# Sums over d by halving additions, one s buffer, and x rows transposed in the other half of a tile

## The chip, the cores and the metric

One core of a Trainium2 chip runs the kernel. The metric is the time of one execution on the device in microseconds; of several runs the median counts. PE is the matmul engine, DVE the vector engine, ACT the scalar engine, POOL the GpSimd engine and SP the engine that here only issues DMAs.

## What is computed

A recommender's interaction tower. For each of 2048 samples 39 embeddings of 16 numbers are gathered from 39 tables; two layers multiply embeddings pairwise and mix the products; the sums over the 16 dimensions d go with 16 dense features through a small head.

```python
e = stack([tbl_0[ids[:, 0]], ..., tbl_38[ids[:, 38]]], axis=1)      # (2048, 39, 16)
def cin_layer(h, h0, W, b):
    z = einsum('bhd,bmd->bhmd', h, h0).reshape(B, -1, 16)
    return relu(einsum('oc,bcd->bod', W, z) + b[None, :, None])
y0 = cin_layer(e, e, W0, b0)                                        # 128 outputs
next_hidden, direct0 = y0[:, :64, :], y0[:, 64:, :]
direct1 = cin_layer(next_hidden, e, W1, b1)                         # 128 outputs
z = sum(concatenate([direct0, direct1], axis=1), axis=-1)           # over d
h = concatenate([z, dense_ctx], axis=1)
h = maximum(h @ W_top1 + b_top1, 0); h = maximum(h @ W_top2 + b_top2, 0)
y = h @ W_top3
```

## The kernel before

The 2048 samples are 16 tiles of 128. A tile is worked in two halves of eight d each, h = 0 and h = 1, so that a half has 1024 columns (`COLS`, d by sample). Layer 0 (`L0`) of a half forms four units of products of x rows on DVE (three with 2048 columns, one with 1024); layer 1 (`L1`) forms ten units of 2048 columns from s rows (x again, in another layout) and t rows (the hidden outputs of layer 0). A unit is formed by L701. One unit of layer 0 and four of layer 1 are split in two parts: ACT rounds the unit to a high part (L570), DVE subtracts it to get the low part (L741), and PE multiplies both (L429). The other units are plain and go to PE at full width (L418). Units lie in a ring of four slots (`unit_ring`), highs and lows in rings of two; a slot is free again when PE has used a plain unit or DVE has made the low of a split one.

The order is the same on all engines: layer 0 of half 0 of tile 0 (`PROLOGUE`), and then for each tile i layer 0 of half 1 (`L0_ODD`), layer 1 of half 0 (`L1_EVEN`), layer 0 of half 0 of tile i + 1 (`L0_EVEN`), layer 1 of half 1 (`L1_ODD`). The last tile has no `L0_EVEN`; its second layer 1 is `L1_LAST`. Layer 0 sums into one PSUM tile, layer 1 into another; ACT evacuates each when it is complete (L583, L588), and PE waits for that before it sums there again. DVE then sums over d with reductions (L780): eight columns for the first half, and for the second eight and the sum of the first, two reductions for each layer and tile. They stand behind the second and third step of a layer 1.

How x gets there: POOL gathers the embeddings of a tile with 39 indirect DMAs (L387), with one load of indices ahead of each tile (L400), into one of two `emb` buffers. PE transposes them (L410) in five instructions, ACT copies the result to `x_stage` (L557, L559), SP writes it to DRAM (`x_rows`, L320) and loads it in the layouts for layer 0 (`x_tiles`, L334) and layer 1 (`s_tiles`, L341). The hidden outputs go to DRAM (L345) and come back as `t_tiles` (L350). PE transposes x of tile i + 1 between `L0_ODD` and `L1_EVEN` of tile i, and it waits there in its order for the gather. SP issues in a fixed order too, and whatever it waits for holds what stands behind. The `s_tiles` have a buffer for each half, the `x_tiles` one for both.

After the last tile the head runs: three matmul layers for four blocks of 512 samples.

Of the kernel before, what the change touches and what calls it, by code (L numbers as in the profile page):

```python
# [39 lines left out]
P = 128  # L40
# [46 lines left out]
AHEAD = 1  # L87

# [68 lines left out]
def interaction_kernel(nc, *, dense_t, ids, tables, w0_plain, w0_split, b0, w1_plain, w1_split, b1,  # L157
                       wt1, bt1, wt2, bt2, wt3, ident, out):
    with ExitStack() as ctx:
# [18 lines left out]
        x_tiles = sb("x_tiles", [P0, NX, COLS])  # L178
        s_tiles = sb("s_tiles", [P, HALVES, RX, COLS])
# [19 lines left out]
        feat_b = sb("feat_b", [P, B])  # L199
        wt3_sb = sb("wt3_sb", [P, M2])  # L200
# [8 lines left out]
        w1_split_in = l1_cols[:, 0:len(SPLIT1) * OUT]  # L209
# [4 lines left out]
        wt1_sb = s_tiles[:, 0, 0, :].rearrange("p (a c) -> p a c", c=HID1)  # L214
        wt2_sb = s_tiles[:, 0, 1, :].rearrange("p (a c) -> p a c", c=HID2)
# [36 lines left out]
        s_loaded = [[sem(f"s_loaded{h}_{k}") for k in range(RX)] for h in range(HALVES)]  # L252
# [54 lines left out]
        def _(sp):  # L307
# [6 lines left out]
            def write_x(i):  # L314

                sp.wait_ge(x_staged, i + 1)

                def write(line, first, count, lines=P):
                    to = x_dram[i, line:line + (count - 1) * P + lines].rearrange("(t p) b -> p t b", p=lines)
                    sp.dma_start(to, x_stage[0:lines, first:first + count, :]).then_inc(x_written, 16)  # L320

                for copy in range(2):
                    write(copy * XD, 0, PIECES - 1)
                    write(copy * XD + (PIECES - 1) * P, PIECES - 1, 1, LAST_PIECE)
                write(2 * XD, 0, TAIL_PIECES)
# [616 lines left out]
```

## Time and profile before

| | before |
|---|---|
| median of 3 runs | 1587.52 us (1583.36 to 1589.44) |
| profiled execution | 1585.52 us, its span 1583.7 us |
| mean granted TensorE clock | 0.995 of 2.4 GHz |
| busy: PE, DVE, POOL, ACT | 1468.9, 1430.1, 1158.2, 394.1 us |
| moved by DMA | 257.54 MB, 163 GB/s over the span |

The first 75 us are the first gather and the first loads; from about 123 to 1528 us the tiles run one behind the other; the head takes the rest. A row of the timeline gives the start, the duration, engine, line and operation, and in brackets how long the engine stood before it and what ended that.

### The profile page before, as it was taken

Reading aid. Unit: us, or ns where it says so; the run is one execution under the profiler, and the core shown is the slowest. Engines: PE = TensorE matmul, PEld = TensorE weight load, DVE = VectorE, ACT = ScalarE, POOL = GpSimd, SP = SyncE. Lnnn points to the kernel's source line nnn. Section 1 sums busy time; section 2 is a strip of 40 time slices with the busy share of each in tenths; the row PEclk is TensorE's granted clock in tenths of the full one; section 3 lists DMA queues with packets and bytes.
Section 4 is the critical chain, followed back from the end, with each engine's and each line's share of the span. In section 5 each row is a group of like instructions: output and inputs, shape, how many; then the busy total and the mean of one; then the engine's idle time right before and its main releaser. Section 6 shows DMA issues by size and latency. Waiting matters only on the chain.

```text
span 1583.7 us, 13928 instructions
## 1 busy us (share of the span) xinstructions
PE 1468.9 (93%) x4320; PEld 804.6 (51%) x4320; DVE 1430.1 (90%) x707; ACT 394.1 (25%) x309; POOL 1158.2 (73%) x643
## 2 busy tenths in 40 slices
PE   0069999999999999999999999999999999999999
PEld 0035555555555555555555555555555455555565
DVE  1068999999999999999999999999999999999972
ACT  0012222222222222222212222222212222222244
POOL 7788888888888888888888888888888888100000
PEclk9989999999999999999999999999999999999999
DMA  2588758676787758776787868676777768666300
GB/s 66 112 213 211 174 152 194 164 182 160 200 190 180 190 148 193 171 171 162 198 191 183 186 158 194 162 179 165 186 190 180 190 144 191 161 165 169 80 0 1
DMA packets 112522, 257.54 MB, mean 163 GB/s; under 512 B 19691, under 2 KB 54224, under 8 KB 112485
## 3 DMA queue, kind: packets, MB, share of 16 engines
q1 hardware_dynamic: 92054, 251.84, 63.6%
q0 software_dynamic: 20448, 5.45, 3.7%
q8 instruction: 10, 0.16, 0.0%
q14 instruction: 10, 0.08, 0.0%
HBM read 236.50 MB, written 20.72 MB: 162 GB/s over the span
## 4 chain that ended last, share of the span: by engine, by line
DVE 27%; PE 26%; DMA 20%; issue 15%; SPq 8%; POOL 2%; ACT 1%; DVEq 0%; ACTq 0%; POOLq 0%
DVE unit_ring L701 23%; PE ps L418 17%; DMA x_tiles<-x_rows 11%; DMA x_rows<-x_stage 6%; PE ps L429 5%; SPq L334 3%; SPq L320 3%; DMA y_rows<-l_out 2%; POOL emb L387 2%; SPq L350 2%; DVE low_ring L741 2%; DVE l_out L780 2%; ACT l_out L583 1%; PE ps L492 1%; PE ps L493 0%
## 5 line engine op out<-in xcount | busy, mean ns | idle before, releaser
L387 POOL DMA_INDIRECT emb<-in_tbl,ids_ring x624 | 1148.9, 1841 | 190.2 <-issue 190.2
L418 PE MATMUL ps<-unit_ring,w_sb 128*128 128x512 f32 (+1 forms) x2304 | 1029.5, 598 | 46.5 <-DVE unit_ring L701 43.3
L701 DVE TENSOR_TENSOR unit_ring<-s_tiles,t_tiles 128x2048 f32<-128x2048 f32 x320 | 717.1, 2285 | 12.8 <-PE ps L418 7.8
L418 PEld LDWEIGHTS ps<-unit_ring,w_sb 128*128 128x128 f32 (+1 forms) x2304 | 432.5, 191 | 558.1 <-issue 490.6
L570 ACT ACTIVATE high_ring<-unit_ring 128x2048 fp32r<-128x2048 f32 (+1 forms) x160 | 279.0, 1744 | 869.3 <-DVE unit_ring L701 869.1
L741 DVE TENSOR_TENSOR low_ring<-unit_ring,high_ring 128x2048 fp32r<-128x2048 f32 (+1 forms) x160 | 331.4, 2071 | 2.5 <-ACT high_ring L570 2.5
L701 DVE TENSOR_TENSOR unit_ring<-x_tiles 117x2048 f32<-117x2048 f32 (+1 forms) x128 | 252.9, 2020 | 87.4 <-DMA x_tiles<-x_rows 87.1
L429 PE MATMUL ps<-high_ring,w_high 128*128 128x512 f32 (+1 forms) x576 | 243.2, 503 | 0.0
L429 PE MATMUL ps<-high_ring,w_low 128*128 128x512 f32 (+1 forms) x576 | 179.3, 393 | 0.0
L429 PE MATMUL ps<-low_ring,w_high 128*128 128x512 f32 (+1 forms) x576 | 177.9, 390 | 0.0
L429 PEld LDWEIGHTS ps<-high_ring,w_high 128*128 128x128 f32 (+1 forms) x576 | 109.1, 189 | 86.8 <-issue 76.4
L429 PEld LDWEIGHTS ps<-low_ring,w_high 128*128 128x128 f32 (+1 forms) x576 | 108.2, 188 | 24.3
L429 PEld LDWEIGHTS ps<-high_ring,w_low 128*128 128x128 f32 (+1 forms) x576 | 108.2, 188 | 23.9
L588 ACT ACTIVATE l_out<-ps,b_sb 128x1024 f32<-128x1024 f32 x32 | 35.6, 1113 | 216.6 <-PE ps L429 216.6
L410 PE MATMUL ps_x<-ident_sb,emb 128*128 128x128 f32 (+1 forms) x80 | 12.5, 291 | 64.3 <-DMA emb<-in_tbl,ids_ring 54.8
L780 DVE TENSOR_REDUCE l_out<-l_out 64x128 f32<-64x1024 f32 (+1 forms) x32 | 61.1, 1910 | 0.5
L410 PEld LDWEIGHTS ps_x<-ident_sb,emb 128*128 128x128 f32 (+1 forms) x80 | 10.2, 148 | 66.5 <-issue 64.7
L583 ACT ACTIVATE l_out<-ps,b_sb 128x1024 f32<-128x1024 f32 x32 | 35.5, 1108 | 18.1 <-PE ps L429 18.1
L780 DVE TENSOR_REDUCE feat_a<-l_out 128x1152 f32 (+1 forms) x16 | 34.1, 2130 | 3.5 <-ACT l_out L588 3.5
L780 DVE TENSOR_REDUCE feat_b<-l_out 64x1152 f32 (+1 forms) x16 | 33.9, 2120 | 0.5
L832 DVE TENSOR_TENSOR low_ring<-unit_ring,high_ring 128x512 fp32r<-128x512 f32 x16 | 11.0, 691 | 24.2 <-ACT high_ring L664 24.2
L557 ACT ACTIVATE x_stage<-ps_x 128x512 f32<-128x512 f32 x16 | 9.4, 590 | 47.2 <-PE ps_x L410 47.2
(40 smaller groups left out, 184.8 us busy)
## 6 DMA issues: line engine op xcount, KB each, us to landing
s_tiles<-x_rows SPq DMA_DIRECT2D x160, 512.0 KB, 16.1
x_tiles<-x_rows SPq DMA_DIRECT2D x160, 468.0 KB
t_tiles<-y_rows SPq DMA_DIRECT2D x128, 512.0 KB, 7.7
emb<-in_tbl,ids_ring POOLq DMA_INDIRECT x624, 7.1
x_rows<-x_stage SPq DMA_DIRECT2D x32, 256.0 KB, 7.9
y_rows<-l_out SPq DMA_DIRECT2D x32, 256.0 KB, 3.0
x_rows<-x_stage SPq DMA_DIRECT2D x16, 128.0 KB, 7.1
x_rows<-x_stage SPq DMA_DIRECT2D x32, 56.0 KB, 7.6
```

The lines of the kernel that those rows point to most:

```text
L320: sp.dma_start(to, x_stage[0:lines, first:first + count, :]).then_inc(x_written, 16)
L334: sp.dma_start(x_tiles[:, j, :], x_view(i, h, j)).then_inc(x_loaded[j], 16)
L350: sp.dma_start(t_tiles[:, h, j, :], t_view(i, h, j)).then_inc(t_loaded[h][j], 16)
L387: nc.gpsimd.indirect_dma_start(out=emb[i % EMBS][:, f * D:(f + 1) * D], out_offset=None, in_=tables[f], in_offset=bass.IndirectOffsetOnAxi ...
L418: mm = nc.tensor.matmul(acc[:, cols], weights[:, order.index(pair), :], unit_ring[0:rows, slot, n, cols], start=(first and n == 0), stop=( ...
L429: mm = nc.tensor.matmul(acc[:, cols], weights[:, order.index(pair), :], ring[0:rows, slot, n, cols], start=False, stop=(last and n == len( ...
L570: nc.scalar.activation(high_ring[0:rows, (turn.splits + order) % NSPLIT, 0:len(unit), :], unit_ring[0:rows, (turn.units + formed - 1) % NU ...
L583: nc.scalar.activation(l0_cols, ps_0[:], ACT.Relu, bias=b0_sb[:]).then_inc(l0_evacuated, 1)
L588: nc.scalar.activation(l1_cols, ps_1[:], ACT.Relu, bias=b1_sb[:]).then_inc(l1_evacuated, 1)
L701: nc.vector.tensor_tensor(out[:, 0:len(unit), :], operand(left, [a for a, _ in unit]), operand(right, [b for _, b in unit]), ALU.mult).the ...
L741: nc.vector.tensor_tensor(low_ring[0:rows, slot, part, :], whole, high_ring[0:rows, slot, part, :].bitcast(F32), ALU.subtract).then_inc(lo ...
L780: nc.vector.tensor_reduce(result, rows.rearrange("p d b -> p b d"), AX_X, ALU.add).then_inc(done, 1)
```

## The change

Three edits. The reductions over d become additions: ACT puts the two halves of `direct0` (64 rows each) on the 128 rows of one tile and both halves of `direct1` side by side, and DVE adds halves of the columns, `sum0` in three levels and `sum1` in four, all of them in `L1_EVEN`, for `direct0` of this tile and `direct1` of the one before. ACT evacuates layer 0 in two instructions, hidden rows and direct rows. At the end ACT moves 64 rows of sums and DVE adds them once (`join_sums0`). The s rows have one buffer for both halves; a piece is loaded when the layer 1 before has used it. The x rows of tile i + 2 are transposed between `L0_EVEN` and `L1_ODD` of tile i, staged and written there, and SP's order is rewritten to suit.

```diff
+LEVELS0, LEVELS1 = 3, 4
...
-        x_tiles = sb("x_tiles", [P0, NX, COLS])
-        s_tiles = sb("s_tiles", [P, HALVES, RX, COLS])
+        head_tiles = sb("x_tiles", [P, NX, COLS])
+        x_tiles = head_tiles[0:P0]
+        s_tiles = sb("s_tiles", [P, RX, COLS])
...
+        hidden = sb("hidden", [H1, COLS])
+        direct0 = sb("direct0", [P, COLS])
+        direct1 = sb("direct1", [P, HALVES, COLS])
...
-            return bass.AP(rows.tensor, rows.offset + k * (D * P) + h * COLS,
+            return bass.AP(rows.tensor, rows.offset + (F + k) * (D * P) + h * COLS,
...
+            def load_s(i, h, done=None, turn=None):
+                views = [s_view(i, h, k) for k in range(RX)]
                 for k in range(RX):
                     if turn is not None:
-                        sp.wait_ge(units_formed, turn.units + 2 * (k + 1))
-                    sp.dma_start(s_tiles[:, h, k, :], s_view(i, h, k)).then_inc(s_loaded[h][k], 16)
+                        sp.wait_ge(units_formed, before(done, turn).units + 2 * (k + 1))
+                    sp.dma_start(s_tiles[:, k, :], views[k]).then_inc(s_loaded[k], 16)
...
-            load_s(0, 1)
+            write_x(1)
+            load_x(1, 0, before(0, L1_EVEN).units)
             write_y(0, 1)
             load_t(0, 1)
-            with sp.Fori(0, TILES - 1) as i:
-                write_x(i + 1)
-                load_x(i + 1, 0, before(i, L1_EVEN).units)
-                load_s(i + 1, 0, before(i, L1_EVEN))
+            load_s(0, 1, 0, L1_EVEN)
+            def tile(i, next_rows):
                 write_y(i + 1, 0)
                 load_t(i + 1, 0)
+                if next_rows:
+                    write_x(i + 2)
                 load_x(i + 1, 1, before(i, L1_ODD).units)
-                load_s(i + 1, 1, before(i, L1_ODD))
+                load_s(i + 1, 0, i, L1_ODD)
                 write_y(i + 1, 1)
                 load_t(i + 1, 1)
-            sp.wait_ge(units_formed, before(TILES - 1, L1_LAST).units)
+                if next_rows:
+                    load_x(i + 2, 0, before(i + 1, L1_EVEN).units)
+                load_s(i + 1, 1, i + 1, L1_EVEN)
+            with sp.Fori(0, TILES - 2) as i:
+                tile(i, True)
+            tile(TILES - 2, False)
...
-                pe.wait_ge(x_staged, i + 1)
-                pe.wait_ge(next_gathered, count)
-                transpose_x(next_rows)
...
+            def next_x(i, n, count):
+                pe.wait_ge(x_staged, i)
+                pe.wait_ge(gathered[n], count)
+                transpose_x(emb[n])
+            layer0_odd(0)
+            next_x(1, 1, 16 * F)
+            layer1_even(0)
+            layer0_even(0)
+            next_x(2, 0, 2 * (16 * F))
+            layer1_odd(0)
+            with pe.Fori(0, (TILES - EMBS) // EMBS - 1) as turn:
...
+                    i = turn * EMBS + (n + 1)
+                    layer0_odd(i)
+                    layer1_even(i)
+                    layer0_even(i)
+                    next_x(i + 2, (n + 3) % EMBS, (turn + (n + 3) // EMBS + 1) * (16 * F))
+                    layer1_odd(i)
...
-            def evacuate0(i, turn):
+            def evacuate0(i, turn, tile, h):
+                if not (isinstance(tile, int) and tile == 0):
+                    if h == 0:
+                        act.wait_ge(y_written[1], tile * 16)
+                    else:
+                        act.wait_ge(y_written[0], (tile + 1) * 16)
+                elif h == 1:
+                    act.wait_ge(y_written[0], 16)
                 act.wait_ge(splits_used, before(i, turn).splits + C0.splits)
-                nc.scalar.activation(l0_cols, ps_0[:], ACT.Relu, bias=b0_sb[:]).then_inc(l0_evacuated, 1)
-            def evacuate1(i, turn):
+                nc.scalar.activation(hidden[:], ps_0[0:H1, :], ACT.Relu, bias=b0_sb[0:H1]).then_inc(hidden_ready, 1)
+                if h == 0 and not (isinstance(tile, int) and tile == 0):
+                    act.wait_ge(sums0, tile * LEVELS0)
+                nc.scalar.activation(direct0[h * H1:(h + 1) * H1, :], ps_0[H1:P, :],
+                                     ACT.Relu, bias=b0_sb[H1:P]).then_inc(l0_evacuated, 1)
+            def evacuate1(i, turn, h):
                 act.wait_ge(splits_used, before(i, turn).splits + C1.splits)
-                nc.scalar.activation(l1_cols, ps_1[:], ACT.Relu, bias=b1_sb[:]).then_inc(l1_evacuated, 1)
+                if h == 0 and not (isinstance(i, int) and i == 0):
+                    act.wait_ge(sums1, i * LEVELS1)
+                nc.scalar.activation(direct1[:, h, :], ps_1[:],
+                                     ACT.Relu, bias=b1_sb[:]).then_inc(l1_evacuated, 1)
...
+            def next_x(i):
+                act.wait_ge(x_written, i * (16 * X_WRITES))
+                stage_x(i)
+            def tile(i, first=False, next_rows=True):
                 highs0(i, L0_ODD)
                 highs1(i, L1_EVEN, slice(0, AHEAD))
-                act.wait_ge(y_written[0], (i + 1) * 16)
-                act.wait_ge(reduced0, i * HALVES + 2)
-                evacuate0(i, L0_ODD)
-                act.wait_ge(x_written, (i + 1) * (16 * X_WRITES))
-                stage_x(i + 1)
+                evacuate0(i, L0_ODD, i, 1)
+                if first:
+                    next_x(1)
                 highs1(i, L1_EVEN, slice(AHEAD, None))
-                act.wait_ge(reduced1, i * HALVES + 1)
-                evacuate1(i, L1_EVEN)
+                evacuate1(i, L1_EVEN, 0)
                 highs0(i, L0_EVEN)
                 highs1(i, L1_ODD, slice(0, AHEAD))
-                act.wait_ge(y_written[1], (i + 1) * 16)
-                act.wait_ge(reduced0, i * HALVES + 3)
-                evacuate0(i, L0_EVEN)
+                evacuate0(i, L0_EVEN, i + 1, 0)
+                if next_rows:
+                    next_x(i + 2)
                 highs1(i, L1_ODD, slice(AHEAD, None))
-                act.wait_ge(reduced1, i * HALVES + 2)
-                evacuate1(i, L1_ODD)
-            tile(0)
-            with act.Fori(1, TILES - 1) as i:
+                evacuate1(i, L1_ODD, 1)
...
+            act.wait_ge(sums0, TILES * LEVELS0)
+            nc.scalar.activation(feat_b[H1:P, :], direct0_sums[0:H1, :], ACT.Copy).then_inc(sums0_moved, 1)
             highs1(i, L1_LAST, slice(None))
...
-            def reduce_dims(rows, result, i, h, done):
-                if h == 0:
-                    dve.wait_ge(done, i * HALVES + 1)
-                    rows, result = rows[:, 0:DH, :], rows[:, DH, :]
+            def sum0(i, level):
+                if level == 0:
+                    dve.wait_ge(l0_evacuated, i * HALVES + 2)
                 else:
-                    dve.wait_ge(done, i * HALVES + 2)
-                nc.vector.tensor_reduce(result, rows.rearrange("p d b -> p b d"), AX_X, ALU.add).then_inc(done, 1)
-            def reduce0(i, h):
-                dve.wait_ge(l0_evacuated, i * HALVES + h + 1)
-                reduce_dims(l0_out[H1:P], feat_b[H1:P, bass.ds(i * P, P)], i, h, reduced0)
-            def reduce1(i, h):
-                dve.wait_ge(l1_evacuated, i * HALVES + h + 2)
-                reduce_dims(l1_out[:], feat_a[:, bass.ds(i * P, P)], i, h, reduced1)
+                    dve.wait_ge(sums0, i * LEVELS0 + level)
+                n = COLS >> (level + 1)
+                out = direct0[:, 0:n] if level < LEVELS0 - 1 else direct0_sums[:, bass.ds(i * P, P)]
+                nc.vector.tensor_tensor(out, direct0[:, 0:n], direct0[:, n:2 * n], ALU.add).then_inc(sums0, 1)
+            def sum1(i, level):
+                if level == 0:
+                    dve.wait_ge(l1_evacuated, i * HALVES + 3)
+                    pair = direct1
+                else:
+                    dve.wait_ge(sums1, i * LEVELS1 + level)
+                    pair = direct1[:, 0, 0:2 * (COLS >> level)].rearrange("p (a c) -> p a c", a=2)
+                out = pair[:, 0, :] if level < LEVELS1 - 1 else feat_a[:, bass.ds(i * P, P)]
+                nc.vector.tensor_tensor(out, pair[:, 0, :], pair[:, 1, :], ALU.add).then_inc(sums1, 1)
+            def sums_of(before_last, last):
+                ones = [[lambda level=level: sum1(before_last, level)] if before_last is not None else []
+                        for level in range(LEVELS1)]
+                zeros = [[]] + [[lambda level=level: sum0(last, level)] for level in range(LEVELS0)]
+                return [one + zero for one, zero in zip(ones, zeros)]
+            def join_sums0():
+                dve.wait_ge(sums0_moved, 1)
+                nc.vector.tensor_tensor(feat_b[H1:P, :], feat_b[H1:P, :], direct0_sums[H1:P, :],
+                                        ALU.add).then_inc(feat_b_ready, 1)
...
-            reduce0(0, 0)
-            layer1(0, L1_EVEN, 0, (lambda: reduce0(0, 1),))
+            layer1(0, L1_EVEN, 0, sums_of(None, 0))
             layer0(0, L0_EVEN, 1, 0)
-            layer1(0, L1_ODD, 1, (lambda: reduce1(0, 0), lambda: reduce0(1, 0)))
+            layer1(0, L1_ODD, 1)
             with dve.Fori(1, TILES - 1) as i:
                 layer0(i, L0_ODD, i, 1)
-                layer1(i, L1_EVEN, 0, (lambda: reduce1(i - 1, 1), lambda: reduce0(i, 1)))
+                layer1(i, L1_EVEN, 0, sums_of(i - 1, i))
                 layer0(i, L0_EVEN, i + 1, 0)
-                layer1(i, L1_ODD, 1, (lambda: reduce1(i, 0), lambda: reduce0(i + 1, 0)))
+                layer1(i, L1_ODD, 1)
             i = TILES - 1
             layer0(i, L0_ODD, i, 1)
-            layer1(i, L1_EVEN, 0, (lambda: reduce1(i - 1, 1), lambda: reduce0(i, 1)))
-            layer1(i, L1_LAST, 1, (lambda: reduce1(i, 0),), previous=STEPS1)
+            layer1(i, L1_EVEN, 0, sums_of(i - 1, i))
+            layer1(i, L1_LAST, 1, ((), (), (join_sums0,)), previous=STEPS1)
...
-            reduce1(i, 1)
+            for level in range(LEVELS1):
+                sum1(i, level)
```

PE, tile 0: the passage from the end of `L1_EVEN` over `L0_EVEN` (twelve and three groups of two) into `L1_ODD`, first before:

```order
L429 MATMUL ps<-high_ring,w_low 128x512 x2
L429 MATMUL ps<-low_ring,w_high 128x512 x2
L418 MATMUL ps<-unit_ring,w_sb 128x512 x12
L429 MATMUL ps<-high_ring,w_high 128x512 x2
L429 MATMUL ps<-high_ring,w_low 128x512 x2
L429 MATMUL ps<-low_ring,w_high 128x512 x2
L418 MATMUL ps<-unit_ring,w_sb 128x512 x8
```

and now (L438 and L449 are the old L418 and L429, L430 the old L410):

```order
L449 MATMUL ps<-high_ring,w_low 128x512 x2
L449 MATMUL ps<-low_ring,w_high 128x512 x2
L438 MATMUL ps<-unit_ring,w_sb 128x512 x12
L449 MATMUL ps<-high_ring,w_high 128x512 x2
L449 MATMUL ps<-high_ring,w_low 128x512 x2
L449 MATMUL ps<-low_ring,w_high 128x512 x2
L430 MATMUL ps_x<-ident_sb,emb 128x128 x4
L430 MATMUL ps_x<-ident_sb,emb 112x128
L438 MATMUL ps<-unit_ring,w_sb 128x512 x8
```

The five transpositions of x of tile 2 now stand between `L0_EVEN` and `L1_ODD` of tile 0; before, they stood behind `L0_ODD` of tile 1.

DVE, in the loop: from the first low of `L1_EVEN` (`L741`) to its second (`feat_a` and `feat_b` hold the sums), before:

```order
L741 TENSOR_TENSOR low_ring<-unit_ring,high_ring 128x2048
L788 ISA
L779 REGISTER_ALU
L780 ISA
L780 TENSOR_REDUCE feat_a<-l_out 128x128
L719 REGISTER_ALU
L701 TENSOR_TENSOR unit_ring<-s_tiles,t_tiles 128x2048
L719 REGISTER_ALU
L701 TENSOR_TENSOR unit_ring<-s_tiles,t_tiles 128x2048
L740 REGISTER_ALU
L741 TENSOR_TENSOR low_ring<-unit_ring,high_ring 128x2048
```

and now (L793 is the old L741, L753 the old L701; L843 is `sum1`, L832 `sum0`):

```order
L793 TENSOR_TENSOR low_ring<-unit_ring,high_ring 128x2048
L837 ISA
L843 TENSOR_TENSOR direct<-direct 128x1024
L771 REGISTER_ALU
L753 TENSOR_TENSOR unit_ring<-s_tiles,t_tiles 128x2048
L771 REGISTER_ALU
L753 TENSOR_TENSOR unit_ring<-s_tiles,t_tiles 128x2048
L792 REGISTER_ALU
L793 TENSOR_TENSOR low_ring<-unit_ring,high_ring 128x2048
L840 ISA
L843 TENSOR_TENSOR direct<-direct 128x512
L832 TENSOR_TENSOR direct<-direct 128x512
```

Where a reduction stood, the first addition stands; the further ones follow behind the third to fifth step.

## Rows read from the trace of the kernel before

**Rows 1.** The page, section 1: busy time, share of the span, instructions.

```profile
PE 1468.9 (93%) x4320; PEld 804.6 (51%) x4320; DVE 1430.1 (90%) x707; ACT 394.1 (25%) x309; POOL 1158.2 (73%) x643
```

**Rows 2.** Timeline of PE: start, duration, engine, line, operation [idle before, releaser].

```profile
98.89 12.31 PE L418 MATMUL ps<-unit_ring,w_sb 117*128 117x512 f32 x24 [7.33 <-DVE unit_ring L701]
...
156.34 10.46 PE L418 MATMUL ps<-unit_ring,w_sb 117*128 117x512 f32 x24
...
168.03 7.03 PE L418 MATMUL ps<-unit_ring,w_sb 128*128 128x512 f32 x16
...
183.81 7.25 PE L418 MATMUL ps<-unit_ring,w_sb 128*128 128x512 f32 x16
...
211.95 0.71 PE L410 MATMUL ps_x<-ident_sb,emb 128*128 128x128 f32 x5
...
1495.41 7.13 PE L418 MATMUL ps<-unit_ring,w_sb 128*128 128x512 f32 x16 [1.26 <-ACT l_out L588]
...
1527.80 0.39 PE L492 MATMUL ps_x<-high_ring 128*128 128x512 f32 x1
```

**Rows 3.** Timeline of DVE: the first units of layer 0 in tiles 7 and 8.

```profile
729.80 7.82 DVE L701 TENSOR_TENSOR unit_ring<-x_tiles 117x2048 f32<-117x2048 f32 x4
...
779.08 3.42 DVE L701 TENSOR_TENSOR unit_ring<-x_tiles 117x1024 f32<-117x1024 f32 x2 [0.27 <-DMA x_tiles<-x_rows]
...
818.27 4.49 DVE L701 TENSOR_TENSOR unit_ring<-x_tiles 117x2048 f32<-117x2048 f32 x2
```

**Rows 4.** Timeline of POOL: the loads of indices behind gathers 2 and 13.

```profile
194.73 0.60 POOL L400 DMA_DIRECT2D ids_ring<-in_ids  x1
...
1173.32 0.61 POOL L400 DMA_DIRECT2D ids_ring<-in_ids  x1
```

**Rows 5.** Timeline of DVE and POOL from 701 to 708 us.

```profile
701.68 2.28 DVE L741 TENSOR_TENSOR low_ring<-unit_ring,high_ring 128x2048 fp32r<-128x2048 f32 x1
...
702.89 1.90 POOL L387 DMA_INDIRECT emb<-in_tbl,ids_ring  x1 [0.30 <-issue]
...
703.89 1.90 DVE L780 TENSOR_REDUCE l_out<-l_out 128x128 f32<-128x1024 f32 x1
...
705.09 0.94 POOL L387 DMA_INDIRECT emb<-in_tbl,ids_ring  x1 [0.30 <-issue]
...
705.71 4.48 DVE L701 TENSOR_TENSOR unit_ring<-s_tiles,t_tiles 128x2048 f32<-128x2048 f32 x2
...
706.34 2.47 POOL L387 DMA_INDIRECT emb<-in_tbl,ids_ring  x1 [0.30 <-issue]
```

**Rows 6.** Groups of instructions by line: count | busy us, mean ns | idle before.

```profile
L780 DVE TENSOR_REDUCE l_out<-l_out 64x128 f32<-64x1024 f32 (+1 forms) x32 | 61.1, 1910 | 0.5
...
L780 DVE TENSOR_REDUCE feat_b<-l_out 64x1152 f32 (+1 forms) x16 | 33.9, 2120 | 0.5
...
L832 DVE TENSOR_TENSOR low_ring<-unit_ring,high_ring 128x512 fp32r<-128x512 f32 x16 | 11.0, 691 | 24.2 <-ACT high_ring L664 24.2
...
L843 DVE TENSOR_TENSOR low_ring<-s_tiles,high_ring 128x1024 fp32r<-128x1024 f32 x1 | 1.2, 1217 | 0.0
```

**Rows 7.** The page, section 6: DMA issues, KB each, median us to landing.

```profile
s_tiles<-x_rows SPq DMA_DIRECT2D x160, 512.0 KB, 16.1
...
emb<-in_tbl,ids_ring POOLq DMA_INDIRECT x624, 7.1
```

**Rows 8.** Timeline of DVE and of POOL in `L1_ODD` of tile 0.

```profile
170.14 1.90 DVE L780 TENSOR_REDUCE l_out<-l_out 128x128 f32<-128x1024 f32 x1
...
172.58 2.47 POOL L387 DMA_INDIRECT emb<-in_tbl,ids_ring  x1 [0.30 <-issue]
```

**Rows 9.** Timeline of DVE: the longest single wait for an x tile between 200 and 1500 us.

```profile
1403.33 2.29 DVE L701 TENSOR_TENSOR unit_ring<-x_tiles 117x2048 f32<-117x2048 f32 x1 [2.23 <-DMA x_tiles<-x_rows]
```

More of the change, by code:

```diff
@@ L251, in interaction_kernel @@
         x_loaded = [sem(f"x_loaded{j}") for j in range(NX)]
-        s_loaded = [[sem(f"s_loaded{h}_{k}") for k in range(RX)] for h in range(HALVES)]
+        s_loaded = [sem(f"s_loaded{k}") for k in range(RX)]
         t_loaded = [[sem(f"t_loaded{h}_{j}") for j in range(RY)] for h in range(HALVES)]
@@ L314, in write_x, with to @@
             def write_x(i):
+                def to(line, count, lines=P):
+                    return x_dram[i, line:line + (count - 1) * P + lines].rearrange("(t p) b -> p t b", p=lines)
+                whole = [to(copy * XD, PIECES - 1) for copy in range(2)]
+                last = [to(copy * XD + (PIECES - 1) * P, 1, LAST_PIECE) for copy in range(2)]
+                tail = to(2 * XD, TAIL_PIECES)
                 sp.wait_ge(x_staged, i + 1)
-                def write(line, first, count, lines=P):
-                    to = x_dram[i, line:line + (count - 1) * P + lines].rearrange("(t p) b -> p t b", p=lines)
-                    sp.dma_start(to, x_stage[0:lines, first:first + count, :]).then_inc(x_written, 16)
                 for copy in range(2):
-                    write(copy * XD, 0, PIECES - 1)
-                    write(copy * XD + (PIECES - 1) * P, PIECES - 1, 1, LAST_PIECE)
-                write(2 * XD, 0, TAIL_PIECES)
+                    sp.dma_start(whole[copy], x_stage[:, 0:PIECES - 1, :]).then_inc(x_written, 16)
+                    sp.dma_start(last[copy], x_stage[0:LAST_PIECE, PIECES - 1:PIECES, :]).then_inc(x_written, 16)
+                sp.dma_start(tail, x_stage[:, 0:TAIL_PIECES, :]).then_inc(x_written, 16)
             def load_x(i, h, last_use=None):
                 written = i * (16 * X_WRITES) + 16 * X_WRITES
+                views = [x_view(i, h, j) for j in range(NX)]
                 if last_use is not None:
@@ L490, in three_passes @@
+            for i in range(TILES - 3, TILES - 1):
+                layer0_odd(i)
+                layer1_even(i)
+                layer0_even(i)
+                if i + 2 < TILES:
+                    next_x(i + 2, (i + 2) % EMBS, ((i + 2) // EMBS + 1) * (16 * F))
+                layer1_odd(i)
+            i = TILES - 1
+            layer0_odd(i)
+            layer1_even(i)
+            layer1_odd(i, L1_LAST)
             def three_passes(out, high, low, moving_high, moving_low, first, last):
@@ L744, in layer @@
                     if step >= REDUCE_AT and step - REDUCE_AT < len(between):
-                        between[step - REDUCE_AT]()
+                        for work in between[step - REDUCE_AT]:
+                            work()
             def layer0(i, turn, tile, h, previous=STEPS1):
@@ L766, in arrived @@
                         waited.update((("s", k), ("t", j)))
-                layer(STEPS1, P, s_tiles[:, h], t_tiles[:, h], before(i, turn), turn, previous,
+                layer(STEPS1, P, s_tiles, t_tiles[:, h], before(i, turn), turn, previous,
                       arrived, between)
-            def reduce_dims(rows, result, i, h, done):
-                if h == 0:
-                    dve.wait_ge(done, i * HALVES + 1)
-                    rows, result = rows[:, 0:DH, :], rows[:, DH, :]
-                else:
-                    dve.wait_ge(done, i * HALVES + 2)
-                nc.vector.tensor_reduce(result, rows.rearrange("p d b -> p b d"), AX_X, ALU.add).then_inc(done, 1)
```

71 lines of the change are left out of this document (31 added, 40 removed).

## The prediction

> **What bounds the kernel now.** I read the busy shares first [rows 1]: PE 93%, DVE 90%, POOL 73%. Three engines that full do not say which one sets the pace, so I went to the timeline of the middle of the run and worked out how long each needs for one tile of 128 samples.
>
> PE: a layer-0 pass begins at 156.34, and the layer-1 pass behind it at 168.03, so layer 0 takes 11.69 us. Half of a layer-1 pass runs from 168.03 to 183.81 without a gap, 15.78 us, so a pass takes 31.56. A tile is two of each and one transposition of x (0.71): 2 x (11.69 + 31.56) + 0.71 = 87.2 us [rows 2].
>
> DVE: its tile runs from 729.80 to 818.27, 88.47 us, with a wait for an x tile of 0.27 in the row shown. It works about 88.2 us a tile [rows 3].
>
> POOL: it issues 39 gathers a tile. The id load behind gather 2 goes out at 194.73, that behind gather 13 at 1173.32: 978.6 / 11 = 89.0 us a tile [rows 4].
>
> So the pace is DVE's, with PE 1 us under it, and POOL is in step with DVE. That last is the row to look at [rows 5]. A gather instruction that starts under a multiplication (702.89) takes 1.90 us, and it ends at 704.79, 0.90 after that multiplication gave way to the next instruction (703.89). The one that starts under a reduction (705.09) takes 0.94 and does not wait. The next (706.34) starts under a multiplication again, waits for the boundary between the two products of 705.71, at 707.9, and ends 0.9 behind it. So in back-to-back DVE work with two inputs from SBUF POOL gets one gather through per 2.2 us instruction, and only a reduction or an idle DVE lets it go at 0.94 + 0.30 = 1.25 us each.
>
> A rule of the Trainium skill bears on this. SBUF — State Buffer, section Who interferes with whom, says that a DVE instruction with two SBUF inputs contends with a GpSimd instruction that reads SBUF and that tensor_reduce on trn2 never does; the rows agree (1.90 against 0.94). The same place adds, as an inference, that tensor_tensor does not stall the writing of DMA descriptors; the 1.90 us row speaks against that here, where the gather also reads a list of indices. What would follow if the inference held is the third rival.
>
> **The change, part by part.**
>
> *Sums.* Per tile four reductions go. From the means, 2 x 1.91 + 2 x 2.12 = 8.06 us [rows 6]. In their place stand seven additions of 1024, 512, 256, 128 and 512, 256, 128 columns. The rows have 1024 at 1.217 and 512 at 0.691; the straight line through them gives 0.43 for 256 and 0.30 for 128, an estimate. Sum 1.22 + 0.69 + 0.43 + 0.30 + 0.69 + 0.43 + 0.30 = 4.06; each overlaps its neighbour by 0.08, as the multiplications do (705.71 to 707.9), so 3.5. DVE falls to 88.2 - 8.06 + 3.5 = 83.6 us a tile. Taken alone that puts PE's 87.2 last. But the reductions were where POOL ran free, and the additions have two inputs.
>
> *POOL's pace.* A tile has 34 full-length instructions with two inputs (26 products, 8 lows). They let 34 gathers through; the half-length ones and the sums are shorter than the 1.25 a gather needs, so I give them none. The missing 5 of 39 need DVE to be idle for 5 x 1.25 = 6.2 us. At PE's pace DVE idles 87.2 - 83.6 = 3.6 us, room for 2 or 3, so POOL falls behind. Its own pace is 83.6 + 6.2 = 89.8 us. That is the upper bound; the lower is 87.2, if the sums let as many through as the reductions did. I take 89.0, POOL's pace of before, the measured row nearest to it. So the gain in DVE work buys nothing: what is late next is the gather.
>
> *The transposition moves.* Before, x of tile i+2 is transposed behind the second layer 0 of tile i+1; now it stands one layer 1 and one layer 0 earlier, 31.56 + 11.69 = 43.3 us. In steady state before, the gather ends 211.95 - 194.73 = 17.2 us ahead of the transposition [rows 2, 4], and it lands 7.1 after issue [rows 7]: 10 us of slack. The new place asks for 43. So PE must wait once for about 33 us less what POOL gains while DVE stands. PE waits at that place in its own order, and behind the wait stand layer 1, ACT's copy of x, the highs behind that on ACT, and SP's writes of x with the loads of x and s behind them.
>
> Size of the first wait: PE reaches the place at 168.03. DVE can form four units of the next layer 1 and then has no ring slot: the fourth now starts where the reduction stood, at 170.14, and ends 2.2 later, 172.3. POOL begins the 30th gather of tile 2 at 172.58 [rows 8]. Ten at 1.25 make 12.5: 185.1, and the last, issued at 184, lands at 191 to 192. If POOL did not gain, it would be 194.73 + 7.1 = 201.8. I take 192, a wait of 24. After a wait of 7.33 us PE took 12.31 us for 24 matmuls that take 10.46 later [rows 2]; I add 1.9 for that: 194.
>
> *The x wait on DVE* (0.27 in the row) goes, since x is written half a tile earlier; while DVE has slack this is worth nothing. *One s buffer:* a piece is loaded once two units of the previous layer 1 have used it, and is needed when the next layer 1 begins its own two: a whole layer 1 and layer 0 less two units, some 37 us by the passes above. An s load lands 16.1 after its issue [rows 7]. Hidden, unless SP stands. *ACT* evacuates layer 0 in two instructions in place of one; PE needs that bank only a layer 1 later, 31 us, which hides it. In the tail an ACT copy and an addition stand ahead of the last layer 1's lows, and four sums replace one reduction; I allow 2.
>
> **The sum.** Transposition of x of tile 2 at 192 and its restart: 194. Thirteen tiles at 89.0: 1157. From x of tile 15 to the end of the last layer 1 PE has five layer 1 and three layer 0 passes and the transposition: 157.8 + 35.1 + 0.7 = 193.6. Plus the wait between the last two layer 1 passes, 1.26 [rows 2], and 2 of tail: 1547.9. Before, that point is 1527.80. That is +20. The profiled execution took 1585.52 (span 1583.7); 1585.5 + 20 = 1605.5, and I say 1605. The median of the three runs is 1587.52, the profiled execution 2 us under it, so I leave it there.
>
> With 89.8 a tile it is 1616, with 88 it is 1592.
>
> **Rivals.** *PE sets the pace* (chance 0.13). If the sums or DVE's waits let POOL through at 87.2, the thirteen tiles save 13 x 1.8 = 23 us: 1582, no change. For it: PE's 87.2 is the firmest number here. Against it: 34 boundaries for 39 gathers.
>
> *The gathers do not wait for DVE* (0.04). Then gather 2 takes 39 x 1.25 = 49 us, lies ready before 168.03, and PE runs through: 31 layer 1 and 29 layer 0 passes and 14 transpositions are 978.4 + 339.0 + 9.9 = 1327.3, plus 3.3, to end at 1498.6, 29 us before: 1556, faster. The 1.90 us of row 702.89 is against it [rows 5]. The Trainium skill's inference named above would give this.
>
> *Standing SP makes x late* (0.07). SP's loads of x for the other half now stand behind the writes of the next x, which wait for the transposition. By the rows they are back in time; if DVE then waits for x in each tile as in the worst row of before, 2.23 us [rows 9], thirteen tiles add 29: 1634.
>
> **How the numbers follow.** The forecast (0.76) covers 1588 to 1618. The range reaches to the PE case's centre on one side and to the uncompensated first wait, partly, on the other: 1582 to 1620. About 0.5% (8 us) is what a measurement of this kernel can tell from no change, so 1579.6 to 1595.4 counts as the same. Half of the PE case's spread under it gives, with the case of free gathers, 0.08 for faster; the rest of it and the low end of the forecast give 0.16 for the same; 0.76 for slower.
>
> **What would show it.** Right: PE's idle time ahead of the transposition, put down to the gather's DMA, about 24 us at tile 2 and some 20 to 25 more over the other tiles; gathers ending some 89 us apart, with many at 1.9 us and runs of 0.94 where DVE stands; DVE busy near 1360 us; POOL's last gather 7 us ahead of the last transposition. Wrong, towards the PE case: gathers under 88 us apart and PE without idle time after tile 2. Wrong altogether: no first wait at tile 2, or DVE waiting for s or x while PE is idle.

## The result and the profile after

The changed kernel takes 1597.62 us (median of five runs, 1596.29 to 1601.76) against 1585.95 us before (five runs as well): a ratio of 1.0078, interval 1.0063 to 1.0092. It is slower by 11.7 us where the forecast said some 20 (1605). The profiled execution has a span of 1595.8 us against 1583.7 before.

The page of the changed kernel, section 1 (busy us, share of the span, instructions) and section 4 (the chain that ended last, by engine), the first to be read beside [rows 1]:

```profile
PE 1465.7 (92%) x4320; PEld 811.3 (51%) x4320; DVE 1363.2 (85%) x756; ACT 432.6 (27%) x342; POOL 1137.9 (71%) x643
...
POOL 62%; PE 25%; issue 11%; DVE 2%; ACT 0%; DMA 0%; ACTq 0%; POOLq 0%
```

DVE lost 67 us of work and the kernel became slower. The chain tells why: before, it ran through DVE and through the loads of x, and POOL had 2% of it:

```profile
DVE 27%; PE 26%; DMA 20%; issue 15%; SPq 8%; POOL 2%; ACT 1%; DVEq 0%; ACTq 0%; POOLq 0%
```

Now 62% of it is POOL's gathers. Where PE stands for them is in its timeline (start, duration, engine, line, operation, [idle before, releaser]); `L430` is the transposition of x, and these are tiles 1, 2, 6, 7, 9, 13 and 15. They answer to the rows of `L410` and of the head in [rows 2]:

```profile
117.19 1.30 PE L430 MATMUL ps_x<-ident_sb,emb 128*128 128x128 f32 x5 [6.96 <-issue]
...
162.80 0.62 PE L449 MATMUL ps<-low_ring,w_high 117*128 117x512 f32 x2
186.18 1.30 PE L430 MATMUL ps_x<-ident_sb,emb 128*128 128x128 f32 x5 [22.76 <-issue]
187.27 8.40 PE L438 MATMUL ps<-unit_ring,w_sb 128*128 128x512 f32 x16
...
539.95 0.74 PE L430 MATMUL ps_x<-ident_sb,emb 128*128 128x128 f32 x5 [2.00 <-DMA emb<-in_tbl,ids_ring]
...
629.29 0.73 PE L430 MATMUL ps_x<-ident_sb,emb 128*128 128x128 f32 x5 [1.94 <-DMA emb<-in_tbl,ids_ring]
629.86 8.73 PE L438 MATMUL ps<-unit_ring,w_sb 128*128 128x512 f32 x16
...
807.75 1.25 PE L430 MATMUL ps_x<-ident_sb,emb 128*128 128x128 f32 x5 [2.17 <-DMA emb<-in_tbl,ids_ring]
...
1164.12 1.30 PE L430 MATMUL ps_x<-ident_sb,emb 128*128 128x128 f32 x5 [4.91 <-DMA emb<-in_tbl,ids_ring]
...
1341.28 0.71 PE L430 MATMUL ps_x<-ident_sb,emb 128*128 128x128 f32 x5
...
1539.53 0.39 PE L532 MATMUL ps_x<-high_ring 128*128 128x512 f32 x1
```

From tile 2 on there is one large wait of 22.76 us, at tile 2, and four small ones later, 11.0 us together. The large one is put down to "issue", which names no releaser. POOL's timeline of the same stretch shows it: the gathers in front of it, and the load of indices that stands behind the last gather of a tile, here of tiles 1, 2, 3, 6, 7, 8 and 13 (they answer to [rows 4, 8]):

```profile
115.69 0.60 POOL L420 DMA_DIRECT2D ids_ring<-in_ids  x1
...
166.57 1.89 POOL L407 DMA_INDIRECT emb<-in_tbl,ids_ring  x1 [0.30 <-issue]
168.76 0.94 POOL L407 DMA_INDIRECT emb<-in_tbl,ids_ring  x1 [0.30 <-issue]
...
183.75 0.94 POOL L407 DMA_INDIRECT emb<-in_tbl,ids_ring  x1 [0.30 <-issue]
184.69 0.60 POOL L420 DMA_DIRECT2D ids_ring<-in_ids  x1
...
268.28 0.59 POOL L420 DMA_DIRECT2D ids_ring<-in_ids  x1
...
538.46 0.61 POOL L420 DMA_DIRECT2D ids_ring<-in_ids  x1
...
627.86 0.61 POOL L420 DMA_DIRECT2D ids_ring<-in_ids  x1
...
710.99 0.59 POOL L420 DMA_DIRECT2D ids_ring<-in_ids  x1
...
1161.94 0.60 POOL L420 DMA_DIRECT2D ids_ring<-in_ids  x1
```

Gather 2 ends at 184.69 and PE starts 1.49 us later. From 168.76 to there every gather takes 0.94 us or 0.95. DVE's timeline says why: its fourth product begins at 165.37, and then it has no free slot in the ring, because PE stands:

```profile
165.37 2.28 DVE L753 TENSOR_TENSOR unit_ring<-s_tiles,t_tiles 128x2048 f32<-128x2048 f32 x1
192.34 2.29 DVE L753 TENSOR_TENSOR unit_ring<-s_tiles,t_tiles 128x2048 f32<-128x2048 f32 x1 [24.70 <-PE ps L438]
```

Where DVE works without a pause it is the other picture, as in [rows 5]: first DVE, then POOL, in the same few us.

```profile
454.78 2.29 DVE L753 TENSOR_TENSOR unit_ring<-s_tiles,t_tiles 128x2048 f32<-128x2048 f32 x1
456.98 2.29 DVE L793 TENSOR_TENSOR low_ring<-unit_ring,high_ring 128x2048 fp32r<-128x2048 f32 x1
```

```profile
453.78 1.89 POOL L407 DMA_INDIRECT emb<-in_tbl,ids_ring  x1 [0.30 <-issue]
455.98 1.90 POOL L407 DMA_INDIRECT emb<-in_tbl,ids_ring  x1 [0.30 <-issue]
458.19 1.90 POOL L407 DMA_INDIRECT emb<-in_tbl,ids_ring  x1 [0.30 <-issue]
```

One gather to each DVE instruction: the one that starts at 455.98 ends at 457.88, 0.90 after DVE goes from one instruction to the next at 456.98.

### The profile page after: what moved, and what is told of

Same layout as the page of the kernel before. It is cut to its first block, busy times and chain, and to the rows that moved or that the text cites. A ratio compares the mean times of both kernels' runs of the same rounds, so it can differ in the third digit from the quotient of the medians.

```text
span 1595.8 us, 13920 instructions
## 1 busy us (share of the span) xinstructions
PE 1465.7 (92%) x4320; PEld 811.3 (51%) x4320; DVE 1363.2 (85%) x756; ACT 432.6 (27%) x342; POOL 1137.9 (71%) x643
## 4 chain that ended last, share of the span: by engine, by line
POOL 62%; PE 25%; issue 11%; DVE 2%; ACT 0%; DMA 0%; ACTq 0%; POOLq 0%
POOL emb L407 62%; PE ps L438 15%; PE ps L449 6%; DVE unit_ring L753 1%; POOL ids_ring L420 1%; PE ps L532 1%; PE ps L533 0%; PE ps L570 0%; PE ps L534 0%; PE ps_x L533 0%; PE ps_x L532 0%; PE ps_x L534 0%; DVE low_ring L793 0%; DMA emb<-in_tbl,ids_ring 0%; PE ps_x L430 0%
## 5 line engine op out<-in xcount | busy, mean ns | idle before, releaser
L407 POOL DMA_INDIRECT emb<-in_tbl,ids_ring x624 | 1128.6, 1809 | 190.2 <-issue 190.2
L438 PE MATMUL ps<-unit_ring,w_sb 128*128 128x512 f32 (+1 forms) x2304 | 1030.0, 599 | 30.4 <-DVE unit_ring L753 29.0
L753 DVE TENSOR_TENSOR unit_ring<-s_tiles,t_tiles 128x2048 f32<-128x2048 f32 x320 | 721.7, 2288 | 74.8 <-PE ps L438 68.3
L438 PEld LDWEIGHTS ps<-unit_ring,w_sb 128*128 128x128 f32 (+1 forms) x2304 | 438.9, 192 | 530.7 <-issue 507.0
L793 DVE TENSOR_TENSOR low_ring<-unit_ring,high_ring 128x2048 fp32r<-128x2048 f32 (+1 forms) x160 | 331.7, 2073 | 18.1 <-ACT high_ring L610 18.1
L753 DVE TENSOR_TENSOR unit_ring<-x_tiles 117x2048 f32<-117x2048 f32 (+1 forms) x128 | 252.6, 2022 | 90.1 <-DMA x_tiles<-x_rows 76.6
L449 PE MATMUL ps<-high_ring,w_high 128*128 128x512 f32 (+1 forms) x576 | 243.0, 503 | 0.0
L449 PE MATMUL ps<-high_ring,w_low 128*128 128x512 f32 (+1 forms) x576 | 179.0, 392 | 0.0
L449 PE MATMUL ps<-low_ring,w_high 128*128 128x512 f32 (+1 forms) x576 | 177.7, 390 | 0.0
L449 PEld LDWEIGHTS ps<-high_ring,w_high 128*128 128x128 f32 (+1 forms) x576 | 108.9, 189 | 86.8 <-issue 76.5
L449 PEld LDWEIGHTS ps<-low_ring,w_high 128*128 128x128 f32 (+1 forms) x576 | 108.1, 188 | 24.2
L449 PEld LDWEIGHTS ps<-high_ring,w_low 128*128 128x128 f32 (+1 forms) x576 | 108.1, 188 | 23.9
L643 ACT ACTIVATE direct<-ps,b_sb 128x1024 f32<-128x1024 f32 x32 | 35.7, 1115 | 273.1 <-PE ps L449 273.1
L430 PE MATMUL ps_x<-ident_sb,emb 128*128 128x128 f32 (+1 forms) x80 | 14.3, 320 | 95.5 <-DMA emb<-in_tbl,ids_ring 65.7
L430 PEld LDWEIGHTS ps_x<-ident_sb,emb 128*128 128x128 f32 (+1 forms) x80 | 10.9, 162 | 99.1 <-issue 98.2
L630 ACT ACTIVATE hidden<-ps,b_sb 64x1024 f32<-64x1024 f32 x32 | 35.5, 1109 | 23.5 <-PE ps L449 23.4
L843 DVE TENSOR_TENSOR direct<-direct 128x1024 f32<-128x1024 f32 (+2 forms) x48 | 37.0, 772 | 3.2 <-ACT direct L643 3.2
L634 ACT ACTIVATE direct<-ps,b_sb 64x1024 f32<-64x1024 f32 x32 | 35.5, 1110 | 0.8
L832 DVE TENSOR_TENSOR direct<-direct 128x512 f32<-128x512 f32 (+1 forms) x32 | 17.6, 549 | 0.0
```

Of the source, the lines that this page charges most:

```text
L407: nc.gpsimd.indirect_dma_start(out=emb[i % EMBS][:, f * D:(f + 1) * D], out_offset=None, in_=tables[f], in_offset=bass.IndirectOffsetOnAxi ...
L430: last = nc.tensor.transpose(ps_x[0:lines, t * P:(t + 1) * P], rows[:, t * P:t * P + lines], ident_sb[:])
L438: mm = nc.tensor.matmul(acc[:, cols], weights[:, order.index(pair), :], unit_ring[0:rows, slot, n, cols], start=(first and n == 0), stop=( ...
L449: mm = nc.tensor.matmul(acc[:, cols], weights[:, order.index(pair), :], ring[0:rows, slot, n, cols], start=False, stop=(last and n == len( ...
L630: nc.scalar.activation(hidden[:], ps_0[0:H1, :], ACT.Relu, bias=b0_sb[0:H1]).then_inc(hidden_ready, 1)
L634: nc.scalar.activation(direct0[h * H1:(h + 1) * H1, :], ps_0[H1:P, :], ACT.Relu, bias=b0_sb[H1:P]).then_inc(l0_evacuated, 1)
```

## The experiments

### Which part of the change costs: three kernels

The change has three parts, and they can be had apart. The first kernel keeps the additions and the one s buffer and puts the transposition back to its old place. Its edit, against the changed kernel, on PE (SP's and ACT's order go back with it):

```diff
-            layer0_odd(0)
-            next_x(1, 1, 16 * F)
-            layer1_even(0)
-            layer0_even(0)
-            next_x(2, 0, 2 * (16 * F))
-            layer1_odd(0)
...
+            def tile(i, n, count):
                 layer0_odd(i)
+                next_x(i + 1, n, count)
                 layer1_even(i)
                 layer0_even(i)
...
                 layer1_odd(i)
```

> The changed kernel with its additions and its one s buffer, but x of tile i+1 transposed, staged and written where the kernel before does it, between L0_ODD and L1_EVEN of tile i. If the gather is the cause (theory 1): no first wait of 22.8 us at tile 2, PE at 87.2 us a tile until the 10 us of slack are used up, then POOL's pace of some 88.9: 1562 to 1569 us, faster than both. If the one s buffer and SP's order are the cause (theory 2): the loss stays, 1594 or more.

Measured: 1563.32 us (1551.30 to 1568.26), ratio to before 0.9836, interval 0.9784 to 0.9888. That is in theory 1's range. So two parts of the change gain 23 us, and the third takes 34 away. This kernel is faster than both. The two kinds of PE waits that matter in it (line waited for, what for, us in total, times, longest; the 53.8 and the 19.0 belong to the first tile, and every version has them):

```profile
PE ps_x L420 <- DMA emb<-in_tbl,ids_ring: 58.9, 2, 53.8
...
PE ps L428 <- DVE unit_ring L729: 31.1, 10, 19.0
```

A share of the chain tells whose work the end followed from, and not what that cost: in this kernel, too, most of the chain is POOL's.

```profile
POOL 69%; PE 17%; issue 12%; DVE 2%; ACT 0%; DMA 0%; ACTq 0%; POOLq 0%
```

The second kernel is the opposite: the kernel before, with its reductions and two s buffers, and the transposition moved, in PE's order as the change has it and with SP's and ACT's steps moved likewise:

```diff
-            tile(0, emb[1], gathered[1], 16 * F)
...
+            layer0_odd(0)
+            next_x(1, 1, 16 * F)
+            layer1_even(0)
+            layer0_even(0)
+            next_x(2, 0, 2 * (16 * F))
+            layer1_odd(0)
```

> The kernel before with its reductions and its two s buffers, but x transposed, staged and written half a tile earlier, with SP's order to suit. Theory 1: the first wait for the gather of tile 2 is there, some 23 us, and DVE has no slack to make up for it, so 1604 to 1618 us, slower than the changed kernel. Theory 2: x comes earlier and nothing else changes, 1580 to 1590 us.

Measured: 1600.55 us (1598.48 to 1602.47), ratio 1.0096, interval 1.0073 to 1.0119. The move alone costs 15 us here, and PE's timeline has the same wait at tile 2:

```profile
188.28 1.30 PE L419 MATMUL ps_x<-ident_sb,emb 128*128 128x128 f32 x5 [19.60 <-issue]
```

The direction is theory 1's; the time is 3 us below its range. The move did what it was made for: DVE's wait for x fell from 87.1 us in 33 times, before, to this (us, times, longest):

```profile
DVE unit_ring L737 <- DMA x_tiles<-x_rows: 69.2, 6, 55.3
```

18 us of x waits went, and little of that shows in the time: from tile 3 to tile 10 a tile takes (895.28 - 278.28) / 7 = 88.1 us from transposition to transposition, where it took (922.42 - 301.19) / 7 = 88.7 before, some 4 us in all, beside a first wait of 19.60.

The third kernel is the kernel before with one s buffer:

```diff
-        s_tiles = sb("s_tiles", [P, HALVES, RX, COLS])
+        s_tiles = sb("s_tiles", [P, RX, COLS])
...
-            load_s(0, 1)
...
-                load_s(i + 1, 0, before(i, L1_EVEN))
+                load_s(i, 1, before(i, L1_EVEN))
...
-                load_s(i + 1, 1, before(i, L1_ODD))
+                load_s(i + 1, 0, before(i, L1_ODD))
```

> The kernel before with one s buffer for both halves, nothing else of the change: a piece is loaded when the layer 1 before has used it. Theory 1: hidden, 1582 to 1590 us, as before, and DVE hardly waits for s. Theory 2: DVE waits for s in each half tile, 1592 to 1600 us.

Measured: 1579.15 us (1574.74 to 1586.89), ratio 0.9965, interval 0.9946 to 0.9984. It costs nothing; that it gains a little was not expected by either theory, and its cause stays open. (The weights of the head go into the place of the x tiles with this edit and are loaded one layer 1 earlier; the head takes 55.9 us in both traces.) From here to the first kernel it is some 16 us, which the additions bring in that place.

### Is it POOL's number of gathers: two doses, at the new place

The changed kernel, with 4 of the 39 gathers left out in every tile from tile 2 on (so the values of four tables are stale, and the output is another; the counts that PE waits for follow):

```diff
-                for f in range(F):
+                for f in range(F if i < EMBS else F - 4):
```

> The changed kernel, but from tile 2 on only 35 of the 39 features are gathered (the other four keep the rows of an earlier tile, so the output is not the reference's). Theory 1: the first wait is 5 us shorter (4 x 1.25) and the tiles go at PE's 87.2 us in place of 88.85, 21 us over 13 tiles: some 1571 us. Theory 2: gathers are not what is waited for, 1597 us as the changed kernel.

Measured: 1572.86 us (1572.45 to 1574.36), ratio 0.9921, interval 0.9899 to 0.9942, as theory 1 has it. The same with 2 left out:

```diff
-                for f in range(F):
+                for f in range(F if i < EMBS else F - 2):
```

> The changed kernel with 37 of the 39 gathers from tile 2 on; output differs. Theory 1 (the later of two paces sets the tile: POOL's pace, some 2.2 us for each gather that waits for the end of a DVE product, against TensorE's 87.2): 88.85 - 2 x 2.2 = 84.4 for POOL, so TensorE's 87.2 decides already, as with 35; only the first wait differs, by 2 x 1.25 = 2.5 us from the run with 35: 1575 to 1577 us. Theory 2 (each gather costs its share, whoever is late): half of what leaving out four gave, 1585 us.

Measured: 1575.95 us (1573.79 to 1577.05), ratio 0.9935, interval 0.9916 to 0.9954. The first two gathers are worth 21.7 us, the next two 3.1. That is a threshold and not a share per gather: with 37 PE's own pace decides already. The chain that ended last, with 35:

```profile
PE 90%; issue 3%; POOL 2%; DVE 2%; DMA 2%; SPq 0%; ACT 0%; ACTq 0%; POOLq 0%; DVEq 0%
```

POOL's 62% are gone, and what remains of the first wait stands in PE's timeline:

```profile
181.10 1.30 PE L430 MATMUL ps_x<-ident_sb,emb 128*128 128x128 f32 x5 [20.25 <-issue]
```

### The same dose at the old place

The first kernel (additions, one s buffer, old place), again with 4 gathers left out from tile 2 on; the edit is the line shown above.

> The additions and the one s buffer with the transposition in its old place, and 35 of the 39 gathers from tile 2 on; output differs. Theory 1 (what keeps that kernel from TensorE's own time is still POOL, whose two late gathers cost waits of 2.1 and 5.0 us and a restart each): about 7 to 10 us under it, 1553 to 1556 us. Theory 2 (the rest is DVE's waits for x tiles, 45 us in all after the first, or the moves of DVE and TensorE against each other): 1561 us or above.

Measured: 1553.7 us (1548.24 to 1560.35), ratio 0.9803, interval 0.9757 to 0.9849. Here PE has 91% of the chain and does not wait at any transposition from tile 2 on. So, with gathers that are never late in the steady state, the new place still costs 1572.86 - 1553.7 = 19 us, about the first wait of 20.25. With all gathers it costs 34.

### Is the debt paid once: tile 2 alone

The changed kernel with 30 of 39 gathers left out in tile 2 alone (PE's counts follow):

```diff
-                for f in range(F):
+                for f in range(F - 30 if i == 2 else F):
```

> The changed kernel with the last 30 of the 39 gathers left out in tile 2 alone; the rows of the tile before the previous one stay in their place, so the output differs. All other tiles gather all 39. Theory 1 (the place asks POOL for a lead of some 23 us once, and after that POOL's own pace is what PE follows): gather 2 ends some 49 us sooner than at 184.69, near 135, the wait of 22.8 us goes, and POOL's lead lasts for the rest of the run, so that TensorE goes at its 87.2 a tile: the x of tile 15 is transposed at about 163.4 + 13 x 87.2 = 1297 in place of 1341, and the time is about 1597.6 - 44 = 1553 us. Theory 2 (the pace of 88.85 belongs to the new order itself, and only the first wait is a matter of tile 2): 163.4 + 13 x 88.85 = 1318.5, 22.8 us less than the changed kernel, about 1575 us.

Measured: 1562.02 us (1553.69 to 1566.72), ratio 0.9832, interval 0.9789 to 0.9875. That lies between the two. The four runs spread from 1553.69 to 1566.72, and the trace is that of the slowest. 35.6 us went, far more than the first wait of 22.76, so theory 2 (a pace that belongs to the order) falls. But theory 1 wanted 44. PE's timeline shows no wait at tile 2, and then two late ones, at tiles 12 and 15:

```profile
163.69 0.71 PE L430 MATMUL ps_x<-ident_sb,emb 128*128 128x128 f32 x5
...
251.08 0.71 PE L430 MATMUL ps_x<-ident_sb,emb 128*128 128x128 f32 x5
...
1039.17 0.74 PE L430 MATMUL ps_x<-ident_sb,emb 128*128 128x128 f32 x5 [1.98 <-DMA emb<-in_tbl,ids_ring]
...
1307.59 1.30 PE L430 MATMUL ps_x<-ident_sb,emb 128*128 128x128 f32 x5 [4.89 <-issue]
```

POOL's loads of indices behind gathers 2, 3 and 12 of this kernel:

```profile
132.29 0.61 POOL L420 DMA_DIRECT2D ids_ring<-in_ids  x1
218.39 0.60 POOL L420 DMA_DIRECT2D ids_ring<-in_ids  x1
...
1037.73 0.59 POOL L420 DMA_DIRECT2D ids_ring<-in_ids  x1
```

Gather 2 ended 163.69 - 132.29 = 31.4 us ahead. From there to gather 12 PE does not stop for a gather, and POOL's pace from gather 3 on is (1037.73 - 218.39) / 9 = 91.0 us a tile, 3.8 behind PE's 87.2. Gather 3 ended 251.08 - 218.39 = 32.7 us ahead; 32.7 / 3.8 is 8.6 tiles, and the first late gather is that of tile 12, nine tiles on. Theory 1 had the mechanism right, and was wrong to let the lead last to the end.

## Why the prediction was right, and where its sizes were off

Direction and mechanism held. The sum, term by term, against the trace of the changed kernel:

| term | forecast | measured |
| --- | --- | --- |
| transposition of x of tile 2 begins | 192 | 186.18 |
| restart behind it | 1.9 | 1.96 |
| 13 tiles, transposition of tile 2 to that of tile 15 | 1157.0 (89.0 each) | 1155.10, of which 1.96 is the restart |
| from there to the start of the head | 196.9 | 198.25 |
| start of the head | 1547.9 | 1539.53 |
| against 1527.80 before | +20.1 | +11.7 |

**The first wait: right size, two errors that are hidden in it.** Forecast 24 us, measured 22.76. The step that failed is the landing. Gather 2 was to end at 185.1 and ended at 184.69, but I then added the median landing of section 6, 7.1 after issue [rows 7]. PE started 1.49 us after the last gather ended, at tile 6 1.5 us (538.46 to 539.95), at tile 13 2.2. That is the 5.8 us by which the first term is off, some 70% of the 8.4 us by which the sum missed. In the kernel before, the price was real. There the last gather of tile 1 ends at 114.94, where the load of indices behind it starts, and PE, which waits at that place too, goes on 7.2 us later:

```profile
114.94 0.60 POOL L400 DMA_DIRECT2D ids_ring<-in_ids  x1
```

```profile
122.15 1.30 PE L410 MATMUL ps_x<-ident_sb,emb 128*128 128x128 f32 x5 [9.55 <-issue]
```

In the changed kernel the same two are 115.69 and 117.19, 1.5 us apart. The second error comes from the same landing: PE was at the place of tile 2 at 162.80 + 0.62 = 163.4, not at 168.03, because it had x of tile 1 at 117.19 and not at 122.15; from there to the place it took 46 us in both. (The reductions are not the reason: with them and one s buffer PE had x of tile 1 at 118.46, with the transposition moved and two s buffers at 122.18.) The second error cancels, since POOL got its free run as much earlier: 13 gathers at 1.25 us from 168.76, where I had counted ten from 172.58.

**The restart** was 1.9 in the forecast, from a row of before. Measured: the transpositions take 1.30 in place of 0.71, and 16 matmuls 8.40 in place of 7.03, 1.96 together.

**POOL's pace** of 89.0 came out as (1161.94 - 184.69) / 11 = 88.8. That the gain in DVE work buys nothing in this order, since the gather is what is late next, is the main step of the forecast, and the two doses show it: two gathers fewer in a tile, and the time is 21.7 us less. The bounds were less good. I had 89.8 as POOL's own pace and the upper end; beside a PE that does not stand it is 91.0, by the trace with 9 gathers in tile 2. The 88.8 is what the two settle on: a stop of PE stops DVE, and lets POOL catch up. Behind the stops at tiles 2 and 7 the next gather took 83.6 and 83.1 us (268.28 - 184.69, 710.99 - 627.86), though not behind each: behind that at tile 6 it took 89.4. That this comes out so near the 89.0, which POOL had beside the reductions that are now gone, is in part luck.

**What the 13 tiles lose** over PE's 87.2 (1155.10 - 1133.6 = 21.5 us) I would have put down to waits. The waits for gathers are 11.0. Nearly as much, 8.2, comes from slower matmuls behind them, in the transpositions and the 16 matmuls that follow: 1.96 at tile 2, 1.7 at tile 7 (8.73 in place of 7.03), 1.8 at tile 9 (1.25 and 8.25), 2.8 at tile 13 (1.30 and 9.23). That leaves 2.3 us without a name. The windows of PE show the clock, as the mean of its two levels, 1.2 and 2.4 GHz, in parts of 2.4 (start:end, length, busy, granted clock, DMA share, GB/s):

```profile
163.00:186.00 23.00, 0.42 (x2) 0.57 0.53 109
186.00:198.00 12.00, 11.82 (x32) 0.83 0.61 157
198.00:275.00 77.00, 77.00 (x225) 1.00 0.66 152
...
630.00:640.00 10.00, 10.00 (x24) 0.83 0.81 186
```

**The other parts.** The additions measured 1216, 684, 415 and 281 ns for 1024, 512, 256 and 128 columns, where two rows and the line through them gave 1217, 691, 430 and 300; DVE is busy for 1363.2 us, near the 1360 that I named:

```profile
L843 DVE TENSOR_TENSOR direct<-direct 128x1024 f32<-128x1024 f32 x16 | 19.5, 1216 | 3.2 <-ACT direct L643 3.2
...
L832 DVE TENSOR_TENSOR direct<-direct 128x256 f32<-128x256 f32 x16 | 6.6, 414 | 0.0
L832 DVE TENSOR_TENSOR direct_sums<-direct 128x128 f32 x14 | 3.9, 281 | 0.0
```

The one s buffer is hidden, as said; alone it is even 6.7 us better. Of the x wait of DVE 18 us went in the run with the move alone, and some 4 us of the time with it. ACT's two evacuations show no wait of PE that matters: `PE ps L438 <- ACT direct L643` is 1.2 us, once. The tail took 1.4 us more than I allowed. One sign failed: the last gather ended 10.6 us ahead of the last transposition (1330.71 and 1341.28), not 7, and PE did not wait there.

**The rivals.** *PE sets the pace* would have been 1582. That is what the kernel does when two gathers a tile are left out (1576). With all 39 PE is stopped five times from tile 2 on, and it does not hold. *The gathers do not wait for DVE* falls: the gather at 455.98 takes 1.90 us under one DVE instruction with two inputs from SBUF, those at 168.76 and after 0.94 without. The Trainium skill infers, in SBUF — State Buffer, section Who interferes with whom, that tensor_tensor does not stall the writing of descriptors; this gather does wait, but it also reads its list of indices from SBUF, and these rows do not tell which of the two is held up. *Standing SP makes x late* falls too: DVE waits for x tiles 76.6 us in all, against 87.1 before.

**What I did not see** is that the sums and the move should be costed apart. The forecast says "the gain in DVE work buys nothing", and that is nearly so at the new place (1600.55 us with the reductions, 1597.62 with the additions and one s buffer). At the old one it brings some 16 us (from 1579.15 to 1563.32), because there the transposition asks POOL for no lead that it hasn't got: POOL falls behind little by little, and PE meets it late and for a few us (2.08 at tile 5, 5.00 at tile 14), in place of at once and all along.

## What to carry to other kernels

When a step is moved forward in an engine's order, work out how long ahead of its old place each of its inputs was ready; what the new place asks beyond that is paid at once, by everything behind it in the order, and afterwards each small lag of the producer is a wait too, since no slack is left. A landing time that a profile gives for the kernel before need not hold in the changed one: here it was 7.2 us at one wait before and 1.5 at the same wait after. An engine with a moderate busy share (POOL, 71%) can still be the slowest, if its instructions wait inside themselves: read its pace from marks in its own timeline, and under the load that it will have. Try each part of a change apart: here two parts gain 23 us and the third loses 34.

## What the runs showed of the hardware

Three things that I had not expected. A gather that starts under a DVE instruction with two inputs from SBUF ends some 0.9 us after DVE goes on to its next instruction (457.88 against 456.98); in the trace of before this holds within 0.1 us for all 496 gathers that start so, and the other 128, under a reduction or beside an idle DVE, take 0.94 to 0.99 us. In the changed kernel nine of 501 do not wait. POOL is then in step with DVE, 1.90 + 0.30 = 2.20 us a gather, beside 1.25 when DVE stands.

A wait of 2 us on PE can cost nearly twice its length: behind 1.94 us of idle time at 629.29 the granted clock is 0.83 for ten us (part of them at 1.2 GHz) and 16 matmuls take 1.7 us longer; behind 2.00 us at 539.95 they do not (7.03 us for the 16, granted clock 1.00 from 540 to 550). What decides between the two I can't tell from these runs.

The time from the end of a tile's last gather to PE's start is not one number. Where PE waits for it in the changed kernel it is 1.4 to 2.2 us. In the kernel before it was 7.2 at tile 1, near the median landing of 7.1 in its section 6. The kernel with the move alone has 6.4 at tile 1 (115.79 to 122.18) and 1.5 at tile 2. At tile 1 it is 1.4 to 1.6 in all seven traces with one s buffer, and 6.4 and 7.2 in the two with two. Why is not shown. Open remains, too, why one s buffer in place of two makes the kernel before 0.35% faster, with its bounds of 0.16% to 0.54%: in its trace x of tile 1 is transposed 3.7 us sooner (118.46), but at tile 15 nothing of that is left (1371.03 against 1370.49).
